# State-space stage of a hybrid kernel: three bfloat16 parts of B and C formed on ScalarE and GpSimd from one projection, shorter bias rows, fewer spare matmuls

**Profiler page.** One profiled execution on the slowest core, in us unless ns is written; L12 is line 12 of the kernel. 1 busy time (PEld: TensorE's weight loads), 2 busy tenths in 40 slices (PEclk: granted clock), 3 DMA queues, 4 the chain that ended last, 5 costly groups with the idle time before them and its releaser, 6 DMA issues.

```text
span 407.3 us, 5744 instructions
## 1 busy us (share of the span) xinstructions
PE 347.4 (85%) x1910; PEld 237.5 (58%) x1910; DVE 297.9 (73%) x514; ACT 256.5 (63%) x701; POOL 207.2 (51%) x162
## 2 busy tenths in 40 slices
PE   4868998999999969698988989898898989879674
PEld 3256775655576455375756657575665757557442
DVE  2674477888845452979797887979788797978563
ACT  1112278888925625869687786868778776862261
POOL 3985000000002970969587695958668595956000
PEclk9995699999986999999999999999999999997977
DMA  7950300000000302460615435170634336070000
GB/s 224 325 102 5 114 2 2 0 2 3 0 2 2 105 0 83 178 251 12 258 45 217 125 136 223 39 259 24 239 93 167 118 145 260 6 255 0 2 0 13
DMA packets 19781, 41.07 MB, mean 101 GB/s; under 512 B 8016, under 2 KB 10656, under 8 KB 19624
## 3 DMA queue, kind: packets, MB, share of 16 engines
q1 hardware_dynamic: 19464, 40.38, 29.5%
q10 hardware_dynamic: 288, 0.33, 0.3%
HBM read 40.31 MB, written 0.39 MB: 100 GB/s over the span
## 4 chain that ended last, share of the span: by engine, by line
PE 38%; issue 27%; DVE 14%; POOL 11%; ACT 8%; DMA 1%; POOLq 1%; DVEq 0%; SPq 0%
PE PS L691 15%; DVE big L1148 6%; PE PS L698 5%; DVE big L1139 3%; ACT PS L1455 2%; POOL rms L1625 2%; POOL big L1582 2%; ACT hs L1393 2%; PE PS L640 2%; PE PS L685 2%; PE PS L639 2%; PE PS L711 1%; PE PS L659 1%; PE PS L638 1%; POOL w2t L1607 1%
## 5 line engine op out<-in xcount | busy, mean ns | idle before, releaser
L1148 DVE TENSOR_TENSOR_SCAN big<-PS,big 128x1024 f32<-128x1024 f32 x48 | 108.4, 2282 | 1.1 <-ACT PS L1455 0.3
L1649 POOL TENSOR_TENSOR big<-big 128x1024 f32<-128x1024 f32 x36 | 84.6, 2352 | 4.4 <-issue 1.6
L1455 ACT ACTIVATE PS<-unit_t,amat 128x255 f32<-128x255 f32 x192 | 81.8, 467 | 6.8 <-DVE big L1148 2.8
L691 PE MATMUL PS<-big,cst 128*128 128x256 f32 x288 | 72.0, 395 | 0.1
L1640 POOL TENSOR_TENSOR big<-unit_t,big 128x1024 f32<-128x1024 f32 x24 | 57.6, 2400 | 5.0 <-issue 3.7
L691 PEld LDWEIGHTS PS<-big,cst 128*128 128x128 f32 x288 | 54.1, 194 | 10.1 <-POOL big L1649 0.9
L1592 POOL CAST bias<-big 96x1536 bf16<-96x1536 f32 x1 | 1.5, 1459 | 93.2 <-DVE big L1078 93.2
L1263 ACT ACTIVATE big<-PS 128x512 f32<-128x512 f32 (+1 forms) x43 | 24.7, 583 | 22.8 <-PE PS L521 7.4
L1631 POOL TENSOR_TENSOR unit_t<-unit_t 128x256 f32<-128x256 f32 x12 | 8.7, 725 | 51.1 <-ACT unit_t L1423 51.1
L717 PE MATMUL PS<-cst 128*128 128x256 f32 x124 | 31.9, 383 | 0.0
L659 PE MATMUL PS<-stack,pick_b 96*128 96x256 bf16 x144 | 22.3, 278 | 11.0 <-DVE big L1139 11.0
(11 more groups left out here) (337 smaller groups left out, 674.0 us busy)
## 6 DMA issues: line engine op xcount, KB each, us to landing
big<-spill SPq DMA_DIRECT2D x60, 512.0 KB, 6.2
w3t<-in_w SPq DMA_DIRECT2D x1, 1588.0 KB, 14.2
big<-routed SPq DMA_DIRECT2D x8, 128.0 KB, 2.8
w2t<-in_w SPq DMA_DIRECT2D x1, 896.0 KB, 10.4
cst<-in_const SPq DMA_DIRECT2D x1, 848.0 KB, 8.2
w5t<-in_w SPq DMA_DIRECT2D x1, 812.0 KB, 10.9
w2t<-in_wm SPq DMA_DIRECT2D x1, 768.0 KB, 4.6
w1t<-in_w SPq DMA_DIRECT2D x1, 385.0 KB, 8.7
```

Of the source, the lines that this page charges most:

```text
L691: pe.matmul(yps, ident, hc[:, g, s], start=False, stop=False)
L1148: v.tensor_tensor_scan(flat(hst[:, g]), flat(da[g % 2]), flat(dbu[:, g]), 0.0, ALU.mult, ALU.add).then_inc(sem("m_h"), 1)
L1455: one = act.activation(da[g % 2][:, n, 1:N], dt[u % 2][:, 1:N], ACT.Exp, scale=amat[:, u // 2, col:col + 1])
L1649: pool.tensor_tensor(hc[:, g], hst[:, g], csp[u % 2][:, SG * g:SG * (g + 1)], ALU.mult)\
```

**Starting point.**

| what | value |
|---|---|
| median of 3 runs | 408.89 us (408.79 to 409.14) |
| profiled execution, its own time | 409.06 us |
| span of its trace | 407.3 us |
| state-space stage in the trace | about 150 to 379 us |
| mean granted clock of PE | 0.945 of full speed |
| busy share of the span | PE 85%, DVE 73%, ACT 63%, POOL 51%, weight loads 58% |

**Computes.**

```
xz = x @ in_w;  u, z = split(xz)
uc = silu(causal_conv4(u) + cb)
dt_r, Bm, Cm = split(uc @ xp_w)            # 16, 16, 16 columns
dt = softplus(dt_r @ dt_w + dt_b)
h  = exp(dt * A) * h + (dt * uc) * Bm      # scan over 256 tokens, 128 channels x 16 states
y  = sum_s h * Cm + uc * D
out = (y * silu(z)) @ out_w
```

**Modification.**

- prep_x projects once, with all 96 columns; split_hi, split_mid and the matrices less_hi and less_mid are gone.
- ACT copies 96 rows out in float32 and in bfloat16 (prep_xd); POOL subtracts the second from the first on rows 0 to 63 (rest); ACT writes those rows back as bfloat16 (prep_middle, behind the softplus and ahead of prep_z); POOL subtracts rows 32 to 63 once more (prep_split, between weigh(u, 2) and prep_gz). spread_first waits for this last step.
- The bias parts lie on partitions 0 to 5, 32 to 37 and 64 to 69, one layer each, in rows of 256 numbers; the matmul picks the layer with a broadcast column of pick_b. The wait for x_w moves behind them.
- Of four spare matmuls in a unit the change keeps two, and the one between transpose and prep_in goes. Ahead of unit 0 the spare ones around the splits become seven in a row.

```diff
-                pe.matmul(ups, bias[:, i, :, 0], ones[:], start=True, stop=False)
+                pe.matmul(ups, bias[:, :, 0], pick_b[:, i:i + 1].to_broadcast([96, N]), start=True, stop=False)
...
-                pe.matmul(xd[64:96], wxd[:, i, 0:32], uc[b], start=True, stop=True).then_inc(sem("m_xd"), 1)
-                pe.matmul(xd[0:64], wxd[:, i, 0:64], uc[b], start=True, stop=False).then_inc(sem("m_xd"), 1)
-
-            def split_hi(u):
...
-            def split_mid(u):
...
+                pe.matmul(xd, wxd[:, i], uc[b], start=True, stop=True).then_inc(sem("m_xd"), 1)
...
-                pe.wait_ge(sem("m_xs"), 4 * u + 4)
+                pe.wait_ge(sem("m_stack"), u + 1)
...
-                    keep_awake(3, 6)
+                    keep_awake(2, 6)
                     prep_transpose(u + 1)
-                    keep_awake(1, 6)
                     prep_in(u + 1)
...
-                if more:
-                    split_hi(u + 1)
                 sum_y(u, 1)
-                if more:
-                    split_mid(u + 1)
...
-                act.activation(xds[u % 2][:], xd[64:96], ACT.Copy, scale=0.5).then_inc(sem("m_xs"), 1)
-                act.activation(stack[u % 2][64:96], xd[64:96], ACT.Copy, scale=0.5).then_inc(sem("m_xs"), 1)
+                act.wait_ge(sem("m_xd"), u + 1)
+                act.activation(xds[u % 2][:], xd, ACT.Copy, scale=0.5).then_inc(sem("m_xs"), 1)
+                act.activation(stack[u % 2][:], xd, ACT.Copy, scale=0.5).then_inc(sem("m_xs"), 1)
+
+            def prep_middle(u):
+
+                act.wait_ge(sem("m_rest"), u + 1)
+                act.activation(stack[u % 2][0:64], rest[:], ACT.Copy).then_inc(sem("m_xs"), 1)
...
-                act.wait_ge(sem("m_less"), 2 * u + 1)
-                act.activation(stack[u % 2][32:64], xd[32:64], ACT.Copy, scale=0.5).then_inc(sem("m_xs"), 1)
...
-                act.wait_ge(sem("m_less"), 2 * u + 2)
-                act.activation(stack[u % 2][0:32], xd[0:32], ACT.Copy, scale=0.5).then_inc(sem("m_xs"), 1)
...
-            pool.wait_ge(sem("x_w"), 1)
             pool.wait_ge(sem("ld_brow"), 48)
-            raw = bias[:].rearrange("p i n t -> p (i n t)")
-            pool.tensor_copy(raw, braw).then_inc(sem("m_split"), 1)
+            pool.tensor_copy(bias[:], braw[:]).then_inc(sem("m_split"), 1)
...
-            pool.tensor_copy(raw[64:96], brest[64:96]).then_inc(sem("m_weights"), 1)
+            pool.tensor_copy(bias[64:96], brest[64:96]).then_inc(sem("m_weights"), 1)
+            pool.wait_ge(sem("x_w"), 1)
...
+            def prep_split(u):
+
+                b = u % 2
+                pool.wait_ge(sem("m_xs"), 3 * u + 2)
+                pool.tensor_tensor(rest[:], xds[b][0:64], stack[b][0:64], ALU.subtract).then_inc(sem("m_rest"), 1)
+                pool.wait_ge(sem("m_xs"), 3 * u + 3)
+                pool.tensor_tensor(stack[b][32:64], rest[32:64], stack[b][32:64], ALU.subtract).then_inc(sem("m_stack"), 1)
+                pool.wait_ge(sem("m_stack"), u + 1)
```

More of the change, by code:

```diff
@@ L192, in hybrid @@
         hs2 = two("hs2", [P, HALF, P])
-        xds, stack = two("xds", [32, N]), two("stack", [96, N], BF16)
-        pick_b, less_hi, less_mid = (sb(n, [96, size], BF16) for n, size in (("pick_b", 32), ("less_hi", 32), ("less_mid", 32)))
+        xds, stack = two("xds", [96, N]), two("stack", [96, N], BF16)
+        rest = sb("rest", [64, N])
+        pick_b = sb("pick_b", [96, 32], BF16)
         wcv = w2t[:, 0:NL * 2 * P].rearrange("p (i t n) -> p i t n", i=NL, t=2)
@@ L199, in hybrid @@
         alog, amat = sb("alog", [P, NL, DS]), sb("amat", [P, NL, DS])
-        bias = sb("bias", [96, NL, P, 2], BF16)
-        ones = sb("ones", [96, N], BF16)
+        bias = sb("bias", [96, P, 2], BF16)
         wrT, dtw = (unit_t[0:RANK, NL * P * n:NL * P * (n + 1)].rearrange("p (i n) -> p i n", i=NL) for n in range(2))
-        braw = big[0:96, 22528:22528 + 2 * NL * P]
-        brest = unit_t[0:96, 2 * NL * P:4 * NL * P]
+        braw, brest = sb("braw", [96, P, 2]), sb("brest", [96, P, 2])
         ssq, msq, rms = two("ssq", [P, 2]), two("msq", [P, 2]), two("rms", [P, 2])
@@ L261, in _ @@
                 b = u % 2
-                sp.wait_ge(sem("m_xs"), 4 * u + 1)
+                sp.wait_ge(sem("m_xs"), 3 * u + 1)
                 sp.dma_start(spill[b], xds[b][2 * SG:7 * SG, :]).then_inc(sem("st_B"), 16)
@@ L636, in prep_x @@
                 pe.wait_ge(sem("m_uc"), u + 1)
-                pe.matmul(dtp, bias[:, i, :, 1], ones[:], start=True, stop=False)
+                pe.matmul(dtp, bias[:, :, 1], pick_b[:, i:i + 1].to_broadcast([96, N]), start=True, stop=False)
                 pe.matmul(dtp, wdt[:, i], uc[b], start=False, stop=True)
-                pe.matmul(xd[64:96], wxd[:, i, 0:32], uc[b], start=True, stop=True).then_inc(sem("m_xd"), 1)
-                pe.matmul(xd[0:64], wxd[:, i, 0:64], uc[b], start=True, stop=False).then_inc(sem("m_xd"), 1)
-            def split_hi(u):
[L644 to L647, removed]
-            def split_mid(u):
-                pe.wait_ge(sem("m_xs"), 4 * u + 3)
-                pe.matmul(xd[0:32], less_mid[32:64], stack[u % 2][32:64], start=False, stop=True).then_inc(sem("m_less"), 1)
+                pe.matmul(xd, wxd[:, i], uc[b], start=True, stop=True).then_inc(sem("m_xd"), 1)
             def replicate(u, first):
@@ L725, in _ @@
             prep_x(0)
[L726 to L730, removed]
+            keep_awake(7)
             for u in range(UNITS):
@@ L1463, in _ @@
             prep_softplus(0)
+            prep_middle(0)
             prep_z(0)
@@ L1493, in _ @@
                     prep_softplus(u + 1)
+                    prep_middle(u + 1)
                     prep_z(u + 1)
@@ L1520, in _ @@
         def _(pool):
-            pool.memset(braw, 0.0).then_inc(sem("m_rows"), 1)
+            pool.memset(braw[:], 0.0).then_inc(sem("m_rows"), 1)
             for to, value in ((turn_t, LOG_TURN), (a_t, LOG_A), (b_t, LOG_ROOT * LOG_B), (a2_t, LOG_A2)):
@@ L1524, in _ @@
             pool.memset(zero_t[:], 0.0)
-            pool.memset(ones[:], 1.0)
             pool.memset(power_t[:], -0.5)
@@ L1586, in _ @@
             pool.tensor_copy(pick_b[:], CONST.of(cst, "pick")[0:96])
[L1587 to L1589 removed]
             pool.wait_ge(sem("ld_brow"), 48)
[L1591 to L1592 removed]
+            pool.tensor_copy(bias[:], braw[:]).then_inc(sem("m_split"), 1)
             pool.wait_ge(sem("m_split"), 1)
             pool.wait_ge(sem("m_wp"), 1)
[L1595 removed]
+            pool.tensor_tensor(brest[:], braw[:], bias[:], ALU.subtract).then_inc(sem("m_split"), 1)
             pool.wait_ge(sem("m_split"), 2)
             for r in range(32, 96, 32):
[L1598 removed]
+                pool.tensor_copy(bias[r:r + 32], brest[r:r + 32]).then_inc(sem("m_split"), 1)
             pool.wait_ge(sem("m_split"), 4)
[L1600 removed]
+            pool.tensor_tensor(brest[64:96], brest[64:96], bias[64:96], ALU.subtract).then_inc(sem("m_split"), 1)
             pool.wait_ge(sem("m_split"), 5)
[L1602 removed]
+            pool.tensor_copy(bias[64:96], brest[64:96]).then_inc(sem("m_weights"), 1)
+            pool.wait_ge(sem("x_w"), 1)
             pool.wait_ge(sem("m_weights"), 1)
@@ L1655, in _ @@
             pool.tensor_tensor(rstd[:, 8], lnv[:, 8], power_t[:].to_broadcast([P, NG]), ALU.pow).then_inc(sem("u0_rate"), 1)
+            prep_split(0)
             prep_gz(0)
@@ L1665, in _ @@
                 if more:
+                    prep_split(u + 1)
                     prep_gz(u + 1)
```

5 lines of the change are left out of this document (1 added, 4 removed).

**Estimate beforehand.** PE's gapless stretch was taken to bound each unit: 17.6 us saved over eleven units, plus 2.4 ahead of unit 0, less 0.8 for the clock, 19.2 in all, giving 389.7 us, range 384.5 to 399.0.

**After the run.** Run time went down by 4.6%.

| | before | changed |
|---|---|---|
| median (runs) | 409.01 us (408.79 to 410.18, 4) | 393.63 us (389.06 to 395.90, 4) |
| profiled execution, its own time | 409.06 us | 391.46 us |
| span of its trace | 407.3 us | 389.6 us |
| mean granted clock of PE | 0.945 | 0.925 |

The ratio is 0.9536, interval 0.9477 to 0.9595; it leaves out the changed kernel's two runs at 395.8 and 395.9, and the median does not. Forecast were 389.7 us within 384.5 to 399.0. The change is faster, by 15.4 us in the medians and by 19.0 by the ratio, where 19.2 were forecast.

What follows compares the result with a forecast made beforehand.

Steps and rivals of the forecast that it cites:

- PE's stretch sets a unit: State-space units: PE's gapless 10.2 us of each 18.02 us unit shrinks by 1.7 us, other end 1.36.
- the 0.1 for POOL: Each unit: 0.1 us put down for POOL's first drive waiting on its load and delaying prep_rms, ends 0 and 0.6.
- the other end, 0.58: prep_x: the 96-column projection might take 0.58 us instead of 0.43, with 0.63 for sum_skip behind it.
- The new path of B and C: Each unit, projection to stack: the added POOL operations stay hidden, the stack being ready 1.9 us before PE wants it.
- The rival of a smaller gain in each unit: Units gain less through 96-column extras or a late load delaying prep_rms; 398.5 us by both, chance 0.25.
- Its price by the first part alone: Smaller-gain rival with only the 96-column extra, 1.36 a unit with 0.1 off: 392.6 us; no separate chance.
- Ahead of unit 0: Before the first unit: shorter bias chain 1.4 us (ends 0.8 and 2.3) plus first preparation 1.0, together 2.4 us.
- the sign that it falls under 0.5 us: Ahead of unit 0: DVE's 1.71 us wait at L1098 was to drop under 0.5 us if the forecast held.
- The first preparation: Ahead of unit 0: one projection and split waits fewer, so the first drive comes 1.0 us earlier, ends 0.5 and 1.7.
- I take off 0.8 (ends 0 and 3): First unit: 0.8 us of gain taken off because a thinner PE may meet a lower clock, ends 0 and 3.
- Two more signs of being right: In the units: PE clock 1.00 throughout, and spread_first not waiting for POOL.
- the clock falls in some units: Rival: PE's clock falls in some units, so gain and loss nearly cancel; within 0.2% of before, chance 0.04.

Runs made afterwards that it cites:

- e6: e1 with the projection issued twice, 0.43 us more PE work a unit; median 394.31 us, ratio 0.9602, later units 16.75 us.
- e8: e1 with sum_skip moved ahead of prep_x; median 387.29 us, ratio 0.9453, units 16.24 us.
- e12: e1 with POOL's first subtraction issued twice, into a tile nobody reads; median 388.35 us, ratio 0.9478, units 16.2 to 16.6 us.
- e10: The changed kernel run again as it is, on another chip; median 393.78 us, ratio 0.9574.
- e2: The changed kernel with the two dropped spare matmuls put back in unit 0 alone; median 389.78 us, ratio 0.9484.
- e11: The changed kernel with its last two spare matmuls of a unit left out as well; median 416.83 us, ratio 1.0157.
- e3: The kernel before with only two spare matmuls of a unit left out; median 413.29 us, ratio 1.0080.
- e5: The kernel before with only the split changed, all four spare matmuls and old bias parts kept; median 392.05 us, ratio 0.9576.
- e1: The changed kernel with the two dropped spare matmuls of a unit put back; median 389.94 us, ratio 0.9505.
- e4: The kernel before with only the bias parts changed; median 406.41 us, ratio 0.9922.
- e9: e8 with ten spare matmuls instead of seven ahead of unit 0 and eight instead of four within it; median 386.58 us, ratio 0.9452.

**Why the prediction was right, and where it was wrong.**

**PE's stretch sets a unit: right, and to the size.** 1.71 a unit against 1.7 ahead of the 0.1 for POOL. The terms came as put: projection and sum_skip 0.43 each (the other end, 0.58, did not come), the four sums of a unit in a row at 1.73 each, no extra behind splits. e6 shows that it is PE, against the chain of waits. e8 shows how near POOL is: some 0.1 us.

**The new path of B and C: right.** The stack was put 1.9 us ahead of PE's need; in the timeline it is done at 243.82 and wanted at 245.64, 1.8. DVE's L1096 is held to 0.71 beside POOL's second subtraction, as foreseen, and e12, where DVE starts first, has it at 0.43. The 0.1 a unit for a late prep_rms was not needed: the tanh ends at 236.24 and uc starts at 236.86, the same 0.62 apart as before (206.43, and 207.05 for L1112): enough for the 0.55 by which e10's late load moved prep_rms. The rival of a smaller gain in each unit is false. Its price by the first part alone should have read 393.4 (1.26 a unit) and not 392.6, which changes no chance.

**Ahead of unit 0: right in kind, too small.** The bias parts gave 2.46 where 1.4 stood, a little over the upper end of 2.3. Of that, the wait at L1098 gave only 0.43 (1.71 to 1.28, so the sign that it falls under 0.5 us did not come); most of the rest is DVE work that no longer meets POOL's chain (L1095 at 0.43 instead of 1.21, and L1088, which had taken 1.90 and 1.25, at 0.69), which stood in the upper end and not in the sum. The first preparation gave 1.79 where 1.0 stood (end 1.7), but POOL's first drive then waited 0.56 for its load, and 0.71 of it went back before prep_rms. Together 3.5 against 2.4.

**The clock: the mis-sized term.** The step that failed is "I take off 0.8 (ends 0 and 3)" for a first unit with a thinner PE. It measured 4.25. The mechanism was the one named, its price was not worked out. The fall begins where PE waits for the first stack and for DVE (1.37 and 1.32 us of waiting ahead of 160.8), before a single spare of unit 0. While PE has only waits and spares before it, it is almost free: e2's 3.4 us cost 0.04. What costs is how far it reaches into the dense stretch: from 165.9 to 174.4 PE works without a gap at half speed, and half of those 8.5 us, 4.25, is the loss. The same count fits the other profiles (us; the dense stretch is taken to begin with prep_in's first matmul with ht, and unit 0 without a fall to take 15.84, in e3 17.55):

| kernel | fall at unit 0 | half of its part in the dense stretch | unit 0 longer by |
|---|---|---|---|
| changed | 13.7 | 4.24 | 4.25 |
| e10 | 13.7 | 4.37 | 4.39 |
| e11 | 13.7 | 3.72 | 3.74 |
| e3 | 10.2 | 3.28 | 3.22 |
| e5 | 6.8 | 3.14 | 3.07 |
| e1 | 6.8 | 0.35 | 0.51 |
| e2, e4, e6, e8, e12 | 3.4 | 0 | 0 to 0.5 |

So the length goes with the two spares: 13.7 us without them and 3.4 or 6.8 with them behind the new split, 10.2 without them and none (before) or 3.4 (e4) with them behind the old one. But e5, with all spares, lost 3.07, since its fall came later: where a fall begins counts as much, and what sets that is open. I had set the spares' price by the waits that cover them at full clock, and asked of the clock only whether it would fall. Two more signs of being right failed, in unit 0 alone: the clock of 1.00, and a spread_first that doesn't wait for POOL (1.37).

In the profiled run of the changed kernel, 18.8 (11 x 1.71) + 3.66 (ahead of unit 0, 0.12 before x_w among it) - 4.25 - 0.58 (the end, not followed up) make its 17.6. That this stands only 1.6 from the 19.2 forecast is in part luck: 1.2 more than forecast in the units and 1.3 more ahead of them hide most of the 3.5 by which the clock's term was too small. With that term at 0 the forecast's sum is 20.0, and e1, the same kernel with the spares, is 20.3 under before; this too is partly luck, as 18.8 and 3.66 alone would be 22.5. The median lies 2.2 higher still; e10's profile shows one way to it, a later unit that falls, 3.3 us with what led to it, and the fall in the attention blocks would be another. Which of the two the other runs had isn't known. The rival "the clock falls in some units" is thus part of the result, at a small size.

The Trainium skill (TensorE: Matmul & The Clock Gate, Why this matters for your kernels) sets the harm at idle gaps of over about 3 us. e11 shows that keeping under it is not enough: in the unit above the clock fell behind waits of 0.58 and 1.14 us and 0.2 us into a third of 1.19. Nor does the last unit of the kernel before need such a gap: PE's wait there is 2.83 us in all, from 364.25, and by the earlier trace rows the clock fell about 1.2 us into it. The same page of the Trainium skill, in its section A second HAM failure mode, has a kernel in which short idle times between groups of matmuls make the clock swing; e11's waits are of that kind.

**What stays open:** what sets where each fall begins, and why some later units fall and their neighbours don't; which of the two spares counts; and whether e9's longer start keeps the clock at all, and could do so without the 0.87 us that it costs.

**What to carry to other kernels.**

Work that only keeps an engine awake is priced in the unit where that engine has least to do, most often the first, and by how far a fall would reach into dense work, not by the waits that cover it. Where the chain of waits has a link that the timeline doesn't bear out, add a known time to each candidate and see which one comes out in the unit. And measure small terms between two fixed events of the trace: 2.45 us came out to within 0.03 that way in seven profiles of ten, and one wait accounts for the other three, beside medians that scatter by 3. The lowest medians here are those of the change with its spares kept and sum_skip moved up, 387.3 and 386.6 us; e12, which has the spares and extra work, comes to 388.4, so the lead is not clear of noise.

**What the runs showed of the hardware.**

- Two spare matmuls (four records, 1.03 us in the trace) in 16.3 us are the difference between a clock that holds in nearly all units (e10, 393.8 us) and one that falls in all of them (e11, 416.8 us); two more bring 389.9 (e1, on another chip).
- A fall at unit 0 lasts 3.4 us (e2) to 13.7 (changed, e10, e11), and costs about half of what it covers of PE's gapless work: 0.04 us (e2) to 4.4 (e10).
- A fall that comes in some runs and not in others, in a part of the program that no edit touched (some 74 to 80 us), costs 3.05 to 3.11 us: 4 of 13 profiles have it. Before spreads as widely as the others, 407.70 to 412.00.
- DVE's operations with two inputs beside POOL's chain ahead of unit 0 took up to 1.90 (L1088; one of three stayed at 0.69) and 0.69 without it; in a unit, 0.71 when POOL's second subtraction had started first, and 0.43 when DVE had, with POOL's at 0.81 (e12).
